# Graph layers without transposes on TensorE: Gram halves, kernel matrix and norms turned by block loads through DRAM and by VectorE, attention one turn late

## The edit

The half Gram matrices are stored to DRAM and loaded again in blocks of 32 rows, VectorE turns the blocks, and GpSimd adds them to the halves. The kernel matrix takes the same way, without the sum, and the norms are written out as a column and loaded as rows on all partitions. TensorE's three kinds of transposes leave the turn. The attention of a turn moves into the next one: its first graph ahead of the Gram halves, its second behind them. The low parts of x and of the turned kernel matrix are now computed by GpSimd. The residual is loaded into the tile that holds the sum. An exponential reads the completed half in SBUF in place of PSUM. Behind the last turn its attention, layer norm and store run alone.

```diff
-FULL = ("v0", "r0", "v1", "r1", "v2", "h0", "v3",
-        "k0", "l0", "h1", "k1", "l2", "k2", "l1", "k3", "l3", "g0", "g2", "g1", "g3")
-TURNOVER = ("v0", "r0", "v1", "r1", "v2", "h0", "v3", "a0", "a1", "a2", "a3", "b0", "c0", "c1", "b1", "b2", "b3",
-            "k0", "l0", "h1", "k1", "l2", "d0", "d1", "k2", "l1", "k3", "l3",
-            "o0", "o1", "o2", "o3", "g0", "g2", "g1", "g3")
-SHORT = ("v0", "r0", "v1", "r1", "v2", "h0", "v3", "k0", "h1", "k1", "k2", "k3")
+VALUES = ("v0", "v1", "v2", "v3")
+ATTEND = ("k0", "k1", "k2", "k3")
+BEGIN = VALUES + ("l0", "l2", "l1", "l3", "g0", "g2", "g1", "g3")
+FULL = ATTEND + BEGIN
+TURNOVER = ATTEND + VALUES + ("a0", "a1", "a2", "a3", "b0", "c0", "c1", "b1", "b2", "b3",
+                              "l0", "l2", "d0", "d1", "l1", "l3", "o0", "o1", "o2", "o3", "g0", "g2", "g1", "g3")
+SHORT = ATTEND + VALUES
...
+            def swap_half(u, b):
+                sp.wait_ge(half_ready, 2 * (BC * u + NC * (b + 1)))
+                sp.dma_start(half_dram[b].rearrange("(c p) f -> p c f", p=P),
+                             half[:, NC * b:NC * (b + 1)].rearrange("p c g f -> p c (g f)")).then_inc(half_out, 16)
+                sp.wait_ge(rn_ready, B * u + b + 1)
+                sp.dma_start(rn_dram[b].rearrange("(p c) -> p c", p=P),
+                             rn[:, NC * b:NC * (b + 1)]).then_inc(rn_out, 16)
+                sp.wait_ge(half_out, 16 * (B * u + b + 1))
+                for quarter in range(P // BLOCK):
+                    of = slice(BLOCK * quarter, BLOCK * (quarter + 1))
+                    sp.dma_start(halfT[of, b].rearrange("p g c (i a) -> p (g c) i a", a=BLOCK),
+                                 turned_blocks(half_dram[b], quarter)).then_inc(halfT_loaded, 16)
+                sp.wait_ge(rn_out, 16 * (B * u + b + 1))
+                sp.dma_start(rows[:, b], rn_dram[b].partition_broadcast(P)).then_inc(rows_loaded, 16)
+            def swap_kernel(u, b):
+                sp.wait_ge(k_ready, BC * u + NC * (b + 1))
+                sp.dma_start(k_dram[b].rearrange("(c p) f -> p c f", p=P),
+                             t_l[:, NC * b:NC * (b + 1)]).then_inc(k_out, 16)
+                sp.wait_ge(k_out, 16 * (B * u + b + 1))
+                for quarter in range(P // BLOCK):
+                    of = slice(BLOCK * quarter, BLOCK * (quarter + 1))
+                    sp.dma_start(kT[of, b].rearrange("p m (i a) -> p m i a", a=BLOCK),
+                                 turned_blocks(k_dram[b], quarter)).then_inc(kT_loaded, 16)
...
+                for b in range(B):
+                    swap_half(u, b)
+                    if previous is not None:
+                        store(u - 1, previous, b)
+                if previous is not None:
+                    sp.wait_ge(y_stored, START + 16 * B * u)
+                sp.dma_start(s[:], pair_rows(pair)).then_inc(xres_loaded, 16)
+                for b in range(B):
+                    swap_kernel(u, b)
...
+            def whole_gram(u, b):
+                pool.wait_ge(halfT_ready, NC * (B * u + b + 1))
+                for c in range(NC):
+                    i = NC * b + c
+                    nc.gpsimd.tensor_tensor(half[:, i], half[:, i], halfT[:, b, :, c], ALU.add).then_inc(gram_whole, 1)
+            def kernel_low(u, b):
+                pool.wait_ge(kT_hi, B * u + b + 1)
+                nc.gpsimd.tensor_tensor(kT2[:, LO, b], kT[:, b], kT2[:, HI, b].bitcast(F32),
+                                        ALU.subtract).then_inc(kT_ready, 1)
+            def x_low(n, par, t):
+                pool.wait_ge(xT_hi, ND * n + t + 1)
+                nc.gpsimd.tensor_tensor(xT2[par][:, LO, t], x_tr[:, t], xT2[par][:, HI, t].bitcast(F32),
+                                        ALU.subtract).then_inc(xT_ready, 1)
+            def turn(u, par, names, layer, ahead):
+                before = names is not BEGIN
+                if before:
+                    row_scales(u - 1, 0)
+                norms(u, 0)
+                norms(u, 1)
+                if before:
+                    row_scales(u - 1, 1)
+                whole_gram(u, 0)
+                whole_gram(u, 1)
+                kernel_low(u, 0)
+                if ahead:
+                    x_low(u + 2, par, 0)
+                    x_low(u + 2, par, 1)
+                kernel_low(u, 1)
+                if ahead:
+                    x_low(u + 2, par, 2)
+                    x_low(u + 2, par, 3)
...
-                    act.wait_ge(gram_whole, B * u + b + 1)
-                    act.wait_ge(gbias_ready, B * u + b + 1)
+                    act.wait_ge(gram_whole, BC * u + NC * (b + 1))
                     for i in range(NC * b, NC * (b + 1)):
-                        nc.scalar.activation(t_g[:, i], gram[:, i, 1], ACT.Exp, bias=gbias[:, i:i + 1],
-                                             scale=inv_s2[:]).then_inc(eg_ready, 1)
-
-                def normalise(b):
-                    act.wait_ge(ln_step, 2 * (B * u + b) + 2)
-                    for i in range(NC * b, NC * (b + 1)):
-                        nc.scalar.activation(s[:, i], s[:, i], ACT.Identity, bias=nmr[:, i:i + 1],
-                                             scale=rstd[:, i:i + 1]).then_inc(y_ready, 1)
+                        nc.scalar.activation(t_g[:, i], half[:, i, 1], ACT.Exp, scale=inv_s2[:]).then_inc(eg_ready, 1)
+
+                def kernel_high(b):
+                    act.wait_ge(kT_raw, B * u + b + 1)
+                    nc.scalar.activation(kT2[:, HI, b], kT[:, b], ACT.Copy).then_inc(kT_hi, 1)
...
-            def x_low(n, par, t):
-
-                dve.wait_ge(xT_hi, ND * n + t + 1)
-                nc.vector.tensor_tensor(xT2[par][:, LO, t], x_tr[:, t], xT2[par][:, HI, t].bitcast(F32),
-                                        ALU.subtract).then_inc(xT_ready, 1)
...
+                def half_transposed(b):
+                    dve.wait_ge(halfT_loaded, BLOCK_LOADS * (B * u + b + 1))
+                    for g in range(2):
+                        whole = halfT[:, b, g].rearrange("p c f -> p (c f)")
+                        nc.vector.transpose(whole, whole).then_inc(halfT_ready, 1)
+                def kernel_transposed(b):
+                    dve.wait_ge(kT_loaded, BLOCK_LOADS * (B * u + b + 1))
+                    whole = kT[:, b].rearrange("p m f -> p (m f)")
+                    nc.vector.transpose(whole, whole).then_inc(kT_raw, 1)
+                def scaled_adjacency(b):
+                    dve.wait_ge(rows_loaded, 16 * (B * u + b + 1))
+                    for c in range(NC):
+                        nc.vector.tensor_tensor(t_l[:, NC * b + c].rearrange("q (c p) -> q c p", p=P),
+                                                rows[:, b].rearrange("q (p c) -> q c p", p=P),
+                                                adj_off[:, c].rearrange("q (c p) -> q c p", p=P),
+                                                ALU.mult).then_inc(adjr_ready, 1)
                 def cosines(b):
-                    dve.wait_ge(ring_full, order.filled(f"r{b}"))
-                    bank = order.bank(f"r{b}")
-                    for c in range(NC):
-                        ins = nc.vector.tensor_tensor(adj_r[:, NC * b + c], ring[:, bank, 0:C], adj_off[:, c], ALU.mult)
-                        ins.then_inc(ring_free if c == NC - 1 else adjr_ready, 1)
-                    dve.wait_ge(gram_whole, B * u + b + 1)
-                    dve.wait_ge(adjr_ready, B * u + b + 1)
-                    dve.wait_ge(ring_free, order.filled(f"r{b}"))
+                    dve.wait_ge(gram_whole, BC * u + NC * (b + 1))
                     for i in range(NC * b, NC * (b + 1)):
-                        dve.wait_ge(eg_ready, BC * u + i + 1)
+                        dve.wait_ge(adjr_ready, BC * u + i + 1)
                         nc.vector.scalar_tensor_tensor(
-                            out=t_l[:, i], in0=gram[:, i, 0], scalar=0.0, in1=adj_r[:, i],
+                            out=t_l[:, i], in0=half[:, i, 0], scalar=0.0, in1=t_l[:, i],
                             op0=ALU.max, op1=ALU.mult, accum_out=deg[:, b, 0, i - NC * b:i - NC * b + 1]).then_inc(tl_ready, 1)
...
-                lows("v0")
+                if before:
+                    attended(u - 1, 0, order)
                 diagonals(0, 0)
                 diagonals(0, 1)
                 squares(0)
                 diagonals(1, 0)
                 diagonals(1, 1)
                 squares(1)
+                if before:
+                    attended(u - 1, 1, order)
+                half_transposed(0)
+                lows("v0")
+                scaled_adjacency(0)
+                half_transposed(1)
+                lows("v1")
                 cosines(0)
                 gaussians(0)
                 normalisers(0)
                 combine(0)
-                lows("v1")
+                lows("v2")
+                scaled_adjacency(1)
+                lows("v3")
                 cosines(1)
-                lows("v2", "h0")
```

(156 more changed lines are left out.)

106 lines of the change are left out of this document (55 added, 51 removed).

## The program it belongs to

```python
def layer(h, causal_mask, W_lang, W_grav, W_V, W_O, gate_logit, log_sigma):
    z_l = jnp.einsum('bnd,ed->bne', h, W_lang)
    z_g = jnp.einsum('bnd,ed->bne', h, W_grav)
    v = jnp.einsum('bnd,ed->bne', h, W_V)
    zn = z_l / jnp.maximum(jnp.linalg.norm(z_l, axis=-1, keepdims=True), EPS)
    A_l = jnp.maximum(jnp.einsum('bnd,bmd->bnm', zn, zn), 0.0) * not_eye
    sq = jnp.sum(z_g * z_g, axis=-1, keepdims=True)
    d2 = jnp.maximum(sq + jnp.swapaxes(sq, -1, -2) - 2.0 * jnp.einsum('bnd,bmd->bnm', z_g, z_g), 0.0)
    sigma = jnp.exp(log_sigma)
    A_g = jnp.exp(-d2 / (2.0 * sigma * sigma)) * not_eye
    K_l = _row_stochastic_causal(A_l, causal_mask)
    K_g = _row_stochastic_causal(A_g, causal_mask)
    w_l = jax.nn.sigmoid(gate_logit)
    K = w_l * K_l + (1.0 - w_l) * K_g
    out = jnp.einsum('bnm,bmd->bnd', K, v)
    return jnp.einsum('bnd,ed->bne', out, W_O)
x = _layernorm(x + layer(x, adj, ...), axis=-1)
```

## The kernel as it stood

| | |
|---|---|
| median of 3 runs | 1930.13 us (1925.34 to 1930.16) |
| the profiled execution's own time | 1926.23 us |
| its span in the profile | 1924.4 us |
| busy in the span: TensorE matmul (PE) | 1884.8 us, 98% |
| weight loads (PEld) | 1599.3 us, 83% |
| VectorE (DVE) | 1428.9 us, 74% |
| ScalarE (ACT) | 932.8 us, 48% |
| GpSimd (POOL) | 463.1 us, 24% |
| DMA queue of the program, share of 16 engines | 29.8% |

### Its profile

The page is one execution under the profiler, slowest core; times in us unless marked ns, Lnnn a source line. Parts: engine busy times, 40 slices in busy tenths (PEclk is TensorE's granted clock), DMA queues, the critical chain, the costliest instruction groups (busy, mean ns, idle before and its releaser), DMA issues.

```text
span 1924.4 us, 32995 instructions
## 1 busy us (share of the span) xinstructions
PE 1884.8 (98%) x9944; PEld 1599.3 (83%) x9944; DVE 1428.9 (74%) x4312; ACT 932.8 (48%) x1914; POOL 463.1 (24%) x493
## 2 busy tenths in 40 slices
PE   6999999999999999999999999999999999999998
PEld 5999999997788888888888888788888888888886
DVE  6888888886577777777777776577777777677775
ACT  4777777775344344444444443344344444443443
POOL 4878787885000000000000000000000000000000
PEclk9999999999999999999999999999999999999999
DMA  2333333345332222223322222332222223322211
GB/s 88 101 110 114 115 112 117 109 146 165 101 76 65 65 65 76 65 76 88 84 68 65 65 67 66 100 76 65 65 65 76 65 76 88 84 68 65 65 45 66
DMA packets 330165, 160.77 MB, mean 84 GB/s; under 512 B 267883, under 2 KB 268651, under 8 KB 330124
## 3 DMA queue, kind: packets, MB, share of 16 engines
q1 hardware_dynamic: 330124, 160.26, 29.8%
HBM read 109.91 MB, written 50.33 MB: 83 GB/s over the span
## 4 chain that ended last, share of the span: by engine, by line
issue 69%; POOL 5%; POOLq 0%; ACT 0%; ACTq 0%
POOL l_rstd L980 2%; POOL l_rn L976 2%; POOL l_nmr L982 0%; POOLq L972 0%; POOLq L979 0%; POOLq L981 0%; POOLq L975 0%; ACT l_s L1054 0%; ACTq L806 0%; POOL l_expo L969 0%; POOL l_unread L971 0%; POOLq L132 0%
## 5 line engine op out<-in xcount | busy, mean ns | idle before, releaser
L1359 PE MATMUL l_ring<-l_wvo,l_xT 128*128 128x512 f32 x1536 | 379.2, 396 | 0.0
L989 ACT ACTIVATE l_uT<-l_ring 128x512 fp32r<-128x512 f32 x256 | 152.6, 596 | 368.0 <-PE l_ring L1405 368.0
L1359 PEld LDWEIGHTS l_ring<-l_wvo,l_xT 128*128 128x128 f32 x1536 | 281.3, 188 | 54.2
L1100 DVE TENSOR_TENSOR l_uT<-l_ring,l_uT 128x512 fp32r<-128x512 f32 x256 | 176.4, 689 | 146.8 <-ACT l_uT L989 146.8
L1434 PE MATMUL wide<-l_uT,l_xT 128*128 128x512 f32 x1024 | 237.3, 389 | 0.0
L1434 PEld LDWEIGHTS wide<-l_uT,l_xT 128*128 128x128 f32 x1024 | 192.2, 188 | 39.9
L980 POOL TENSOR_TENSOR l_rstd<-l_ve,l_expo 128x2 f32<-128x2 f32 x64 | 44.1, 689 | 741.6 <-DVE l_nmean L1285 741.6
L1359 PE MATMUL l_ring<-l_v,l_kT 128*128 128x512 f32 x768 | 198.9, 394 | 0.4 <-DVE l_kT L1100 0.4
L668 PE MATMUL wide<-a_y,a_e 128*128 128x258 f32 x1536 | 193.8, 285 | 0.5 <-POOL a_e L318 0.5
L989 ACT ACTIVATE l_v<-l_ring 128x512 fp32r<-128x512 f32 x128 | 76.6, 598 | 238.1 <-PE l_ring L1359 238.1
L668 PEld LDWEIGHTS wide<-a_y,a_e 128*128 128x128 f32 x1536 | 189.3, 191 | 0.7 <-POOL a_e L318 0.7
(11 more groups left out here) (150 smaller groups left out, 3405.1 us busy)
## 6 DMA issues: line engine op xcount, KB each, us to landing
l_x_tr<-out_x SPq DMA_DIRECT2D x128, 256.0 KB, 4.7
l_x_res<-out_x SPq DMA_DIRECT2D x32, 1024.0 KB, 5.5
out_x<-l_s SPq DMA_DIRECT2D x64, 512.0 KB, 2.8
a_x_in<-in_x SPq DMA_DIRECT2D x32, 512.0 KB, 3.3
a_x_res<-in_x SPq DMA_DIRECT2D x32, 512.0 KB, 4.2
out_x<-a_yout SPq DMA_DIRECT2D x32, 512.0 KB, 2.8
l_stage_a<-in_wl SPq DMA_DIRECT2D x2, 1024.0 KB, 6.0
l_stage_b<-in_wg SPq DMA_DIRECT2D x2, 1024.0 KB, 8.4
```

What stands on the lines that cost most here:

```text
L989: nc.scalar.activation(target(name, par)[HI], ring[:, order.bank(name)], ACT.Copy).then_inc(hi_ready, 1)
L1100: nc.vector.tensor_tensor(lo, ring[:, order.bank(name)], hi.bitcast(F32), ALU.subtract).then_inc(ring_free, 1)
L1359: ins = nc.tensor.matmul(ring[:, bank], lhs(l, k), rhs(r, k), start=(n == 0), stop=(n == 3 * len(ks) - 1))
```

## Measured

New time over old: 1.2388, so slower.

The changed kernel takes 2387.73 us (median of 4 runs, 2385.21 to 2394.15) against 1928.79 us before, a ratio of 1.2388 (95% interval 1.2356 to 1.2420): 459 us slower.

What follows compares the result with a forecast made beforehand. The prediction took TensorE as the second stage's bound, busy 1447.45 of 1460 us, and summed 1930 - 129 (transposes) + 16 (waiting) + 25 (end) = 1842 us, range 1805 to 1920.

Steps and rivals of the forecast that it cites:

- A trip takes 7.5 us: Gram halves and kernel matrix each go through DRAM: 2.8 us store plus 4.7 us load, two trips 15 us.
- 16 us for all waiting: Second stage: allowance of 0.5 us a turn for VectorE's in-order waits on loads, 16 us in all.
- VectorE, waiting in order, frees ring banks late: Strongest slower case: VectorE waits for turned blocks, TensorE stalls 4.5 us a turn, 144 us, about 1970 us; slower chance 0.17.
- 129 us off TensorE: Second stage: three groups of transposes leave TensorE, 66.3 + 38.4 + 24.3 = 129.0 us, all on the path setting the end.
- the forecast's 45.6 us: Second stage: a turn before the change, 1460 / 32 = 45.6 us, would shrink to about 41.2 us of matmuls.
- GpSimd gets ten operations, about 13 us a turn: Second stage: GpSimd gains ten operations of the size that took 1295 ns, about 13 us a turn.
- forecast as about even: VectorE's work per turn: six block transposes gained, four subtractions for x and two for the kernel matrix lost.
- 25 us more at the end: End of the kernel: the last attention must wait for the last pair's two trips, estimated at 25 us more.
- The chance of 0.80 for a faster kernel: Whole kernel: chance 0.80 that the change makes it faster, beside 0.03 within 0.3% and 0.17 slower.

## Review

### Why the prediction was wrong

**The main cause.** The Gram halves' trip through DRAM costs all of it: with the half's stores, block loads and norm rows left out the kernel took 1928.45 us, with them 2387.73 us. TensorE's idle time in the second stage rises from 83 to 443 us between these two, and its clock, 0.87 of full speed in place of 0.99, stretches the same matmuls by another 105 us. Most of the idle time (364.5 us) sits where the projections wait for ring banks; VectorE, which frees them, meanwhile waits in its list for the half's blocks (458.5 us in all).

**"A trip takes 7.5 us" (a 2.8 us store and a 4.7 us load): the step that failed.** The prediction held that two trips of 7.5 us and the work beside them fit into a turn, and allowed 16 us for all waiting; the trip of the halves alone cost 459 us. In one turn of the changed kernel the second half needed 22 us from ready to loaded: 8.6 us until the in-order transfer list came to its store, 8.1 us for the store to land, 5.3 us for issuing and landing of its loads. The store of 512 KB was 2.8 us by the nearest transfer and 6.6 us in the median after. The 2.8 and 4.7 us were measured where the DMA engines were busy 0.28 of the stage; after the change they were busy 0.48 of it, and the same store of finished rows that gave the 2.8 us took 4.2. The waiting in the one list was left out, and each of the two kinds of trip, made twice a turn, once for each graph, was counted once. The kernel matrix's own trip, with half the bytes, came out at 6.9 us in a turn of the changed kernel, near the 7.5 us forecast, and without the half's trip a turn took 42.3 us for 43.1 before.

**"VectorE, waiting in order, frees ring banks late": the right mechanism, priced too low.** It was named as the strongest way to a slower time, with 4.5 us a turn and 1970 us; it was 11.4 us a turn, and the clock came on top, which the sum didn't hold. Nor is VectorE's wait for the half the only link. With the same transfers made and nobody waiting for those loads the kernel still took 2318.99 us, because the same list came late to the kernel matrix, for whose blocks VectorE then waited 376.8 us; with the list rearranged as well it took 2197.42 us. With VectorE's and ScalarE's steps reordered so that the low parts that free the ring come ahead of the wait for the second half, it took 2495.64 us: TensorE then waited 282.5 us for the turned kernel matrix, so there, too, the chain did not fit into a turn. Each wait that was taken away uncovered the next one behind the same list. How much of this is the place in the list and how much the time on the DMA engines stays open.

**"129 us off TensorE": mis-sized.** That is the sum of busy times of overlapping instructions. From Gram half to Gram half one turn took 43.1 us before (1126.09 to 1169.17 in its timeline; the forecast's 45.6 us spread the ends of the stage over the turns); without the half's trip and without GpSimd's sums it took 40.3 and 39.9 us. So the transposes were worth about 3 us a turn, some 95 us (an estimate from these turns). TensorE's busy time in the stage, in which overlaps count once, fell by 87 us, from 1447.45 to 1360.42.

**"GpSimd gets ten operations, about 13 us a turn": right in size, but not free.** GpSimd's busy time in the stage rose from 105.54 to 523.14 us, 13.05 us a turn. While GpSimd added, VectorE's products of two SBUF tiles took 879 and 820 ns in place of 416 and 415. VectorE's work, forecast as about even, was 1131.88 us in the stage with the sums and 1026.69 without, for 1037.07 before. Leaving out the sums as well as the half's trip brought 1928.45 down to 1865.35 us: 63 us, which eat most of what the transposes gave. The Trainium skill ("SBUF — State Buffer", section "Who interferes with whom") says that VectorE and GpSimd exclude each other on a shared port when the VectorE instruction has two SBUF inputs and GpSimd reads SBUF; these traces agree. Before, the same product read PSUM and one SBUF tile and took 423 ns, but GpSimd hardly worked beside it, so that row alone does not show what the PSUM operand saves.

**"25 us more at the end": right in size, partly by luck.** From the last Gram half's start to the end of the span it was 33.5 us before (1890.91 to 1924.4) and 61.2 us after (2331.07 to 2392.3). The 25 us were an estimate without a sum, beside trips of 7.5 us; the second half's store alone took 8.3 us there.

**The best case.** Even with the half's trip gone nothing was gained (1928.45 against 1927.62 us): about 95 us from the transposes were paid back by the sums' collisions (63 us), the longer end (17 us, 50.1 for 33.5) and waits in the turn between the layers (11.1 us for the weights, which TensorE did not wait for before). The chance of 0.80 for a faster kernel leaned on terms each taken at its best: the full busy time of the transposes, a trip without traffic, sums that disturb nobody.

### What to carry to other kernels

A trip through DRAM is priced from ready to usable on the list that issues it: the wait until the list comes to it, the landing of the store with the other transfers in flight, the issue of every load, the landing; where two trips share one list, the second begins behind all of the first. Ask how long an in-order engine can stand still in a turn: VectorE worked 35.3 us a turn (1128.41 us in 32 turns), which leaves 5 us in a turn of 40.3, and it stood 14.3 us for the half's blocks. What TensorE then idled, it paid for again in clock (105 us beside 360). Price a removed instruction by what the interval of the loop loses, not by its busy time.

### What the runs showed of the hardware

- Issuing a block load mostly costs the transfer list 0.6 to 0.7 us; in the run whose list did not wait for landings, four of them once took 8.08 us.
- A 512 KB store landed in 2.8 us in the median before, and in 4.5 and 8.1 us in one turn of the changed kernel, the longer one issued behind four block loads and another store. Packets under 512 bytes went from 267883 to 681579. The Trainium skill ("DMA: Bandwidth & Descriptors", "Specifications") gives 512 bytes as the least transfer for full rate; no run here changed the size of the packets.
- After a wait of 9.49 us TensorE ran at the lower of its two levels: four matmuls took 2.07 us, 1.07 us ahead of it, and the granted clock was 0.53 in that stretch. The Trainium skill ("TensorE: Matmul & The Clock Gate", Part 1) says that the clock falls to half when the engine has been idle; this row agrees.
